# Layer-norm statistics with cast and square on swapped engines, and normalising two chunks per instruction

## Chip, cores, metric

The kernel runs on all 8 cores of one Trainium2 chip. Each core computes one of the eight sequences of 2048 tokens by itself; the cores exchange nothing. The metric is the device time of the slowest core in microseconds (us). A core has TensorE (matmul; PE in the profile), VectorE (DVE), ScalarE (ACT), GpSimd (POOL) and SyncE (SP), each with its own instruction queue, which it works off in order.

## What is computed

One macaron layer: half a mixture-of-experts feed-forward, linear attention, and the same half feed-forward again, each behind a layer normalisation without weights and each added to x. Cut to what matters:

```python
def _layernorm(x, axis=-1, eps=1e-5):
    m = jnp.mean(x, axis=axis, keepdims=True)
    v = jnp.var(x, axis=axis, keepdims=True)
    return (x - m) / jnp.sqrt(v + eps)

x = x + 0.5 * _L0_ffn_ref(_layernorm(x), ...)
x = x + _L0_attn_ref(_layernorm(x), ...)
x = x + 0.5 * _L0_ffn_ref(_layernorm(x), ...)
```

x is (8, 2048, 1024) in float32. The feed-forward has 16 experts of width 512 (the best two of them per token) and a shared expert of width 2048; it is computed densely, as 20 experts of width 512.

## The kernel before

x lies in SBUF for the whole run as `x_sb`, 128 partitions by NC = 8 blocks of features by 2048 tokens, in float32. The tokens are cut into NT = 4 tiles of TS = 512. One piece of 128 features by 512 tokens, `xs(kc, t)`, is called a chunk here: there are 8 chunks (kc = 0 to 7) in each of 4 token tiles (t). The normalised x goes to `xn` in bf16, in the same layout.

A layer normalisation (`plan_ln`) is planned three times: for the first feed-forward, for attention, and for the second feed-forward. Features lie across partitions, so the sums over them are matmuls with a column of ones (`onec_bf`). It has three parts.

*Statistics, `stats(t)`.* For each chunk ScalarE casts x to bf16 into one half of `t2` (L337; the halves `t2a` and `t2b` alternate), GpSimd multiplies that half with itself into one half of `t1` (L340), and TensorE sums the cast (L343) into PSUM bank `pb[t]` and the square (L348) into `pb[4 + t]`. A half is written again only when its readers are done.

*Row arithmetic, `rowmath(t)`.* VectorE makes mean and variance of the sums (L356 to L362), ScalarE takes the square root (L364), VectorE the reciprocal (L366) and the product with the mean (L368), ScalarE casts both rows to bf16 (L371, L373).

*Normalising, `bca_mm(t)` and `bca_xn(t)`.* TensorE spreads the two rows over 128 partitions (L379, L382), ScalarE copies the shift to SBUF as `bsb` (L388); for each chunk VectorE multiplies x with the scale from PSUM into a half of `t2` (L393), and the shift is added into `xn` (L397) by VectorE for even kc and by GpSimd for odd kc.

The order of the work is that in which the program is written: every operation is appended to its engine's queue, and waits on semaphores are derived from what it reads and writes. `plan_ln` writes stats(0), stats(1), rowmath(0), stats(2), rowmath(1), stats(3), rowmath(2), rowmath(3). So the ScalarE operations of rowmath(0) stand in its queue between those of stats(1) and stats(2), and stats(2) waits there behind them. The normalising of a tile t comes later, ahead of that tile's first use: of the router (L427) and expert 0 in a feed-forward, of the K and V projections (L646) in attention. The loads of the weight slabs (L515, L516, L521) are issued from GpSimd's queue, those of expert 0 and 1 behind all of `stats`.

After the normalisation a feed-forward runs 20 experts by 4 token tiles: gate (L558) and up (L576) matmuls of 32 each, Silu on ScalarE (L581), two multiplies on VectorE (L584, L587), and down matmuls (L534), whose result VectorE adds to x (L539).

Of the kernel before, what the change touches and what calls it, by code (L numbers as in the profile page):

```python
# [16 lines left out]
NC = D // 128  # L17
# [173 lines left out]
def build(n_experts=NE_ALL, do_f1=True, do_attn=True, do_f2=True):  # L191
# [20 lines left out]
    with ExitStack() as ctx:  # L212
        def sb(name, shape, dtype=F32):
            return ctx.enter_context(nc.sbuf_tensor(name, shape, dtype))
# [5 lines left out]
        t1 = sb("t1", [128, 2, TS], BF16)  # L220
        t2 = sb("t2", [128, 2 * TS], BF16)
        w_sb = sb("w_sb", [128, TS])
# [49 lines left out]
        def xs(kc, t):  # L272
            return x_sb[:, kc, t * TS:(t + 1) * TS]

        def xns(kc, t):
            return xn[:, kc, t * TS:(t + 1) * TS]
# [54 lines left out]
        def plan_ln(tag):  # L331
            def stats(t):
                for kc in range(NC):
                    par = kc % 2
                    tk = ("t2a",) if par == 0 else ("t2b",)
                    sl = slice(0, TS) if par == 0 else slice(TS, 2 * TS)
                    P.op("act", lambda e, kc=kc, t=t, sl=sl: e.activation(  # L337
                        t2[:, sl], xs(kc, t), AF.Copy),
                        reads=[("x", kc, t)], writes=[tk])
                    P.op("pool", lambda e, kc=kc, sl=sl, par=par: e.tensor_mul(  # L340
                        t1[:, par, :], t2[:, sl], t2[:, sl]),
                        reads=[tk], writes=[("t1", par)])
                    P.op("pe", lambda e, kc=kc, t=t, sl=sl: e.matmul(  # L343
# [42 lines left out]
            def bca_xn(t):  # L386
                ba, bb = t, 4 + t
                P.op("act", lambda e, bb=bb: e.activation(bsb[:, :], pb[bb][:, :], AF.Copy),  # L388
                     reads=[("pb", bb)], writes=[("bsb",)])
                for kc in range(NC):  # L390
                    tk = ("t2a",) if kc % 2 == 0 else ("t2b",)
                    sl = slice(0, TS) if kc % 2 == 0 else slice(TS, 2 * TS)
                    P.op("dve", lambda e, kc=kc, t=t, ba=ba, sl=sl: e.tensor_mul(  # L393
                        t2[:, sl], xs(kc, t), pb[ba][:, :]),
                        reads=[("x", kc, t), ("pb", ba)], writes=[tk])
                    P.op("dve" if kc % 2 == 0 else "pool",
                         lambda e, kc=kc, t=t, sl=sl: e.tensor_add(  # L397
                             xns(kc, t), t2[:, sl], bsb[:, :]),
                         reads=[tk, ("bsb",)], writes=[("xn", kc, t)])

# [498 lines left out]
```

How the kernel before makes its waits and increments, by code:

```python
                def run(e):  # L178
                    for item in prog:
                        if item[0] == "wait":
                            e.wait_ge(sems[item[1]], item[2])
                        else:
                            inst = item[1](e)
                            for semkey, n in item[2]:
                                inst.then_inc(sems[semkey], n)
```

## Time and profile before

| what | us |
|---|---|
| runs of the kernel | 4328.67 and 4693.44 |
| their median | 4511.05 |
| the profiled execution | 4329.26 |
| its span, first to last instruction on the slowest core | 4327.6 |
| TensorE busy in the span | 3936.7 (91%) |
| VectorE, ScalarE, GpSimd busy | 2084.1, 760.8, 298.7 |

Busy is the time in which an engine executes; a busy TensorE is not TensorE at its peak. The granted clock is TensorE's, as a share of full speed. A row of the timeline has the start, the time from the first start to the last end, engine, line, operation, what it writes and reads, how many instructions were merged, and in square brackets how long the engine had been idle before and what ended that wait.

### The profile page before, as it was taken

Reading aid. Unit: us, or ns where it says so; the run is one execution under the profiler, and the core shown is the slowest. Engines: PE = TensorE matmul, PEld = TensorE weight load, DVE = VectorE, ACT = ScalarE, POOL = GpSimd, SP = SyncE. Lnnn points to the kernel's source line nnn. Section 1 sums busy time; section 2 is a strip of 40 time slices with the busy share of each in tenths; the row PEclk is TensorE's granted clock in tenths of the full one; section 3 lists DMA queues with packets and bytes.
Section 4 is the critical chain, followed back from the end, with each engine's and each line's share of the span. In section 5 each row is a group of like instructions: output and inputs, shape, how many; then the busy total and the mean of one; then the engine's idle time right before and its main releaser. Section 6 shows DMA issues by size and latency. Waiting matters only on the chain.

```text
span 4327.6 us, 50607 instructions; the slowest of 8 cores (4324.2 to 4327.6 us)
## 1 busy us (share of the span) xinstructions
PE 3936.7 (91%) x17496; PEld 1591.7 (37%) x17496; DVE 2084.1 (48%) x3233; ACT 760.8 (18%) x1345; POOL 298.7 (7%) x390
## 2 busy tenths in 40 slices
PE   3699999999999999986877569999999999999997
PEld 0234444444444444432322123444444444444442
DVE  3545554554455555554233454555554554455454
ACT  3111111111111111123443311111111111111110
POOL 5100000000000000012000410000000000000000
PEclk7799999999999999997888779999999999999998
DMA  6022222222223222310020302322232222221222
GB/s 127 1 30 42 37 40 30 34 45 40 30 30 49 40 30 30 49 30 10 1 30 0 49 1 30 49 39 30 30 44 35 39 30 36 43 40 30 30 30 88
DMA packets 119479, 154.28 MB, mean 36 GB/s; under 512 B 3520, under 2 KB 93632, under 8 KB 118208
## 3 DMA queue, kind: packets, MB, share of 16 engines
q0 software_dynamic: 113744, 134.27, 21.2%
q1 hardware_dynamic: 3408, 12.59, 0.9%
q10 hardware_dynamic: 2080, 4.19, 0.3%
q8 instruction: 147, 2.41, 0.2%
q14 instruction: 100, 0.82, 0.1%
HBM read 276.91 MB, written 8.39 MB: 66 GB/s over the span
## 4 chain that ended last, share of the span: by engine, by line
PE 86%; DVE 5%; issue 4%; ACT 2%; POOL 1%; DMA 1%; DVEq 0%; ACTq 0%; POOLq 0%; SPq 0%
PE pb L534 27%; PE pb L576 26%; PE pb L558 25%; PE pb L825 1%; PE pb L657 1%; PE pb L646 1%; PE pb L567 1%; DVE t L393 1%; DVE rows L366 1%; POOL t L340 1%; DMA x_sb<-x_T 1%; DVE xn L397 1%; ACT t L760 0%; ACT t L764 0%; DVE x_sb L539 0%
## 5 line engine op out<-in xcount | busy, mean ns | idle before, releaser
L534 PE MATMUL pb<-h_w,slab 128*128 128x512 bf16 x5120 | 1211.1, 378 | 41.8 <-DVE x_sb L539 4.6
L558 PE MATMUL pb<-xn,slab 128*128 128x512 bf16 x5120 | 1226.4, 383 | 0.0
L576 PE MATMUL pb<-xn,slab 128*128 128x512 bf16 x5120 | 1224.6, 382 | 0.0
L584 DVE TENSOR_TENSOR scr<-sg,w_sb 128x512 f32<-128x512 bf16 x640 | 443.1, 692 | 1277.9 <-ACT sg L581 1277.9
L539 DVE TENSOR_TENSOR x_sb<-x_sb,pb 128x512 f32<-128x512 f32 x1280 | 881.0, 688 | 345.3 <-PE pb L534 343.9
L558 PEld LDWEIGHTS pb<-xn,slab 128*128 128x128 bf16 x5120 | 504.6, 99 | 615.2 <-issue 22.9
L534 PEld LDWEIGHTS pb<-h_w,slab 128*128 128x128 bf16 x5120 | 433.5, 96 | 793.6 <-issue 413.5
L576 PEld LDWEIGHTS pb<-xn,slab 128*128 128x128 bf16 x5120 | 490.5, 98 | 611.9 <-issue 51.2
L581 ACT ACTIVATE sg<-pb 128x512 bf16<-128x512 f32 x640 | 381.2, 596 | 1316.0 <-PE pb L558 1316.0
L587 DVE TENSOR_TENSOR h_w<-scr,pb 128x512 bf16<-128x512 f32 x640 | 440.5, 688 | 162.8 <-PE pb L576 133.2
L572 ACT ACTIVATE w_sb<-pb 128x512 f32<-128x512 f32 x160 | 95.6, 597 | 1653.6 <-PE pb L567 1653.6
L515 POOL DMA_DIRECT2D slab<-WegT x32 | 28.7, 895 | 1479.2 <-PE pb L558 1479.2
L340 POOL TENSOR_TENSOR t<-t 128x512 bf16<-128x512 bf16 x96 | 105.2, 1116 | 285.7 <-ACT t L337 282.5
L646 PE MATMUL pb<-slab,xn 128*128 128x512 bf16 x256 | 68.6, 406 | 39.3 <-DVE t L393 19.6
L427 PE MATMUL pb<-wg_sb,xn 128*128 128x17 bf16 x256 | 16.3, 175 | 93.1 <-POOL xn L397 55.5
L343 PE MATMUL pb<-t,onec_bf 128*1 128x512 bf16 x96 | 48.6, 506 | 53.6 <-ACT t L337 53.6
L521 POOL DMA_DIRECT2D slab<-WedT x32 | 24.1, 754 | 860.1 <-PE pb L534 860.1
L397 POOL TENSOR_TENSOR xn<-t,bsb 128x512 bf16<-128x512 bf16 x48 | 55.2, 1150 | 348.7 <-DVE t L393 348.7
L348 PE MATMUL pb<-t,onec_bf 128*1 128x512 bf16 x96 | 45.5, 474 | 34.9 <-POOL t L340 34.7
L676 DVE TENSOR_TENSOR Ksch<-t 128x512 bf16<-128x512 bf16 x32 | 13.6, 425 | 127.2 <-ACT t L673 127.2
L337 ACT ACTIVATE t<-x_sb 128x512 bf16<-128x512 f32 x96 | 59.0, 626 | 78.3 <-PE pb L343 41.5
L366 DVE RECIPROCAL rows<-rows 1x512 f32<-1x512 f32 x12 | 40.1, 3341 | 59.0 <-ACT rows L364 59.0
(116 smaller groups left out, 1137.4 us busy)
## 6 DMA issues: line engine op xcount, KB each, us to landing
slab<-WegT POOLq DMA_DIRECT2D x32, 1024.0 KB, 11.5
slab<-WeuT POOLq DMA_DIRECT2D x32, 1024.0 KB, 15.8
slab<-WedT POOLq DMA_DIRECT2D x32, 1024.0 KB, 9.4
slab<-WsgT POOLq DMA_DIRECT2D x8, 1024.0 KB, 11.5
slab<-WsuT POOLq DMA_DIRECT2D x8, 1024.0 KB, 15.5
slab<-WsdT POOLq DMA_DIRECT2D x8, 1024.0 KB, 9.4
out_T<-x_sb SPq DMA_DIRECT2D x1, 8192.0 KB, 24.6
x_sb<-x_T ACTq DMA_DIRECT2D x2, 2048.0 KB, 25.7
```

Of the source, the lines that this page charges most:

```text
L340: P.op("pool", lambda e, kc=kc, sl=sl, par=par: e.tensor_mul(t1[:, par, :], t2[:, sl], t2[:, sl]), reads=[tk], writes=[("t1", par)])
L366: P.op("dve", lambda e: e.reciprocal(R(1), R(2)), reads=[("rows", 2)], writes=[("rows", 1)])
L397: lambda e, kc=kc, t=t, sl=sl: e.tensor_add(xns(kc, t), t2[:, sl], bsb[:, :]),
L534: P.op("pe", lambda e, kc=kc, oc=oc, bd=bd, par=par: e.matmul(pb[bd][:, :], slab_d(4, kc, oc), h_w[:, par, kc, :], start=(kc == 0), stop=( ...
L539: P.op("dve", lambda e, oc=oc, t=t_d, bd=bd: e.tensor_add(xs(oc, t), xs(oc, t), pb[bd][:, :]), reads=[("pb", bd), ("x", oc, t_d)], writes= ...
L558: P.op("pe", lambda e, sg_i=sg_i, kc=kc, hc=hc, t=t, bg=bg: e.matmul(pb[bg][:, :], slab_g(sg_i, kc, hc), xns(kc, t), start=(kc == 0), stop ...
L572: P.op("act", lambda e, bw_b=bw_b: e.activation(w_sb[:, :], pb[bw_b][:, :], AF.Copy), reads=[("pb", bw_b)], writes=[("wsb",)])
L576: P.op("pe", lambda e, su_i=su_i, kc=kc, hc=hc, t=t, bu=bu: e.matmul(pb[bu][:, :], slab_g(su_i, kc, hc), xns(kc, t), start=(kc == 0), stop ...
L581: P.op("act", lambda e, hc=hc, bg=bg: e.activation(sg[:, hc % 2, :], pb[bg][:, :], AF.Silu), reads=[("pb", bg)], writes=[("sg", hc % 2)])
L584: P.op("dve", lambda e, hc=hc: e.tensor_mul(t2f[:, :], sg[:, hc % 2, :], w_sb[:, :]), reads=[("sg", hc % 2), ("wsb",)], writes=[("scr32",)])
L587: P.op("dve", lambda e, hc=hc, bu=bu, par=par: e.tensor_mul(h_w[:, par, hc, :], t2f[:, :], pb[bu][:, :]), reads=[("scr32",), ("pb", bu)], ...
L646: P.op("pe", lambda e, kc=kc, sch=sch, n=n, bK=bK: e.matmul(pb[bK][:, :], xn[:, kc, sch * 128:(sch + 1) * 128], slab[n][:, kc * 512:(kc + ...
```

## The change

In `stats`, GpSimd now casts x to bf16 (`tensor_copy`, still L337) and ScalarE squares x itself (activation Square, L340); both read x, neither reads the other's result. The two matmuls stay as they are.

In `bca_xn`, the loop runs over four pairs of chunks. One multiply takes two chunks, one add takes two chunks; the scale in PSUM and the shift in SBUF are read twice by an access pattern with a step of 0. Pairs 0 and 2 are added by VectorE, pairs 1 and 3 by GpSimd. `t2` becomes twice as long: pairs 0 and 2 use its first half (keys `t2a`, `t2b`), pairs 1 and 3 its second half (`t2c`). The lines behind `bca_xn` move down by 7, and the multiply and the add inside it are at L395 and L401.

```diff
-        t2 = sb("t2", [128, 2 * TS], BF16)
+        t2 = sb("t2", [128, 4 * TS], BF16)
...
-                    P.op("act", lambda e, kc=kc, t=t, sl=sl: e.activation(
-                        t2[:, sl], xs(kc, t), AF.Copy),
+                    P.op("pool", lambda e, kc=kc, t=t, sl=sl: e.tensor_copy(
+                        t2[:, sl], xs(kc, t)),
                         reads=[("x", kc, t)], writes=[tk])
-                    P.op("pool", lambda e, kc=kc, sl=sl, par=par: e.tensor_mul(
-                        t1[:, par, :], t2[:, sl], t2[:, sl]),
-                        reads=[tk], writes=[("t1", par)])
+                    P.op("act", lambda e, kc=kc, t=t, par=par: e.activation(
+                        t1[:, par, :], xs(kc, t), AF.Square),
+                        reads=[("x", kc, t)], writes=[("t1", par)])
...
-                for kc in range(NC):
-                    tk = ("t2a",) if kc % 2 == 0 else ("t2b",)
-                    sl = slice(0, TS) if kc % 2 == 0 else slice(TS, 2 * TS)
-                    P.op("dve", lambda e, kc=kc, t=t, ba=ba, sl=sl: e.tensor_mul(
-                        t2[:, sl], xs(kc, t), pb[ba][:, :]),
-                        reads=[("x", kc, t), ("pb", ba)], writes=[tk])
-                    P.op("dve" if kc % 2 == 0 else "pool",
-                         lambda e, kc=kc, t=t, sl=sl: e.tensor_add(
-                             xns(kc, t), t2[:, sl], bsb[:, :]),
-                         reads=[tk, ("bsb",)], writes=[("xn", kc, t)])
+                t2v = t2[:, :].rearrange("p (a b) -> p a b", b=TS)
+                for k2 in range(NC // 2):
+                    kc = 2 * k2
+                    p2 = k2 % 2
+                    tks = [("t2a",), ("t2b",)] if p2 == 0 else [("t2c",)]
+                    P.op("dve", lambda e, kc=kc, t=t, ba=ba, p2=p2: e.tensor_mul(
+                        t2v[:, 2 * p2:2 * p2 + 2, :],
+                        x_sb[:, kc:kc + 2, t * TS:(t + 1) * TS],
+                        bass.AP(pb[ba], 0, [[TS, 128], [0, 2], [1, TS]])),
+                        reads=[("x", kc, t), ("x", kc + 1, t), ("pb", ba)], writes=tks)
+                    P.op("dve" if p2 == 0 else "pool",
+                         lambda e, kc=kc, t=t, p2=p2: e.tensor_add(
+                             xn[:, kc:kc + 2, t * TS:(t + 1) * TS],
+                             t2v[:, 2 * p2:2 * p2 + 2, :],
+                             bass.AP(bsb, 0, [[TS, 128], [0, 2], [1, TS]])),
+                         reads=tks + [("bsb",)],
+                         writes=[("xn", kc, t), ("xn", kc + 1, t)])
```

GpSimd's queue in the statistics of the first normalisation, before. sem_act is ScalarE's semaphore, sem_pe TensorE's, sem_pool its own; esel is a constant made at the start, slab0 and slab2 are weight buffers:

```order
L321 AFFINE_SELECT esel<-esel 16x1024 [waits sem_pool]
L340 TENSOR_TENSOR t1<-t2 128x512 [waits sem_act] x2
L340 TENSOR_TENSOR t1<-t2 128x512 [waits sem_act,sem_pe,sem_pool] x30
L515 DMA slab0<-WegT 128x8x512
L516 DMA slab2<-WeuT 128x8x512
```

The same place in GpSimd's queue after the change (sem_dma_x0 and sem_dma_x1 stand for the loads of x for t=0 and t=1):

```order
L321 AFFINE_SELECT esel<-esel 16x1024 [waits sem_pool]
L337 CAST t2<-x_sb 128x512 [waits sem_dma_x0]
L337 CAST t2<-x_sb 128x512
L337 CAST t2<-x_sb 128x512 [waits sem_pe,sem_pool] x6
L337 CAST t2<-x_sb 128x512 [waits sem_dma_x1,sem_pe,sem_pool]
L337 CAST t2<-x_sb 128x512 [waits sem_pe,sem_pool] x7
```

The squarings that waited for ScalarE are gone from the queue, and casts that wait only for the loads of x and for TensorE stand in their place.

VectorE's queue in the normalising of t=0 in the first feed-forward, before (pb0 holds the scale):

```order
L393 TENSOR_TENSOR t2<-x_sb,pb0 128x512 [waits sem_dma_x0,sem_pe,sem_pool]
L397 TENSOR_TENSOR xn<-t2,bsb 128x512 [waits sem_act,sem_dve]
L393 TENSOR_TENSOR t2<-x_sb,pb0 128x512 [waits sem_pool]
L393 TENSOR_TENSOR t2<-x_sb,pb0 128x512 [waits sem_dve]
L397 TENSOR_TENSOR xn<-t2,bsb 128x512 [waits sem_dve]
L393 TENSOR_TENSOR t2<-x_sb,pb0 128x512 [waits sem_pool]
```

VectorE's queue at the same place after the change, down to the first reduction of the router (gcol):

```order
L395 TENSOR_TENSOR t2<-x_sb,pb0 128x1024 [waits sem_dma_x0,sem_pe,sem_pool]
L401 TENSOR_TENSOR xn<-t2,bsb 128x2x512 [waits sem_act,sem_dve]
L395 TENSOR_TENSOR t2<-x_sb,pb0 128x1024
L395 TENSOR_TENSOR t2<-x_sb,pb0 128x1024 [waits sem_dve]
L401 TENSOR_TENSOR xn<-t2,bsb 128x2x512 [waits sem_dve]
L395 TENSOR_TENSOR t2<-x_sb,pb0 128x1024 [waits sem_pool]
L444 TENSOR_REDUCE gcol<-pb6 128x1 [waits sem_pe]
```

Eight multiplies and four adds have become four and two of double length; of VectorE's waits for GpSimd inside the group one is left, ahead of the last multiply.

## Rows read from the trace of the kernel before

**Rows 1.** Stretches: length; PE, PEld, DVE, ACT, POOL busy; clock; DMA share, GB/s.

```profile
0.00:94.00 94.00, 30.92 (x99) 6.71 (x100) 37.57 (x37) 28.82 (x46) 55.90 (x62) 0.74 0.55 121
...
2500.00:4300.00 1800.00, 1740.29 (x7804) 719.29 (x7804) 908.30 (x1408) 246.19 (x442) 64.36 (x101) 0.98 0.22 33
```

**Rows 2.** The chain of waits that ended last, shares of the span by line.

```profile
PE pb L534 27%; PE pb L576 26%; PE pb L558 25%; PE pb L825 1%; PE pb L657 1%; PE pb L646 1%; PE pb L567 1%; DVE t L393 1%; DVE rows L366 1%; POOL t L340 1%; DMA x_sb<-x_T 1%; DVE xn L397 1%; ACT t L760 0%; ACT t L764 0%; DVE x_sb L539 0%
```

**Rows 3.** Groups of the statistics: busy us, mean ns; idle before, and what ended it.

```profile
L340 POOL TENSOR_TENSOR t<-t 128x512 bf16<-128x512 bf16 x96 | 105.2, 1116 | 285.7 <-ACT t L337 282.5
...
L337 ACT ACTIVATE t<-x_sb 128x512 bf16<-128x512 f32 x96 | 59.0, 626 | 78.3 <-PE pb L343 41.5
```

**Rows 4.** Timeline of stats(2) in the first normalisation.

```profile
46.76 1.13 ACT L337 ACTIVATE t<-x_sb 128x512 bf16<-128x512 f32 x2
...
47.51 0.59 PE L343 MATMUL pb<-t,onec_bf 128*1 128x512 bf16 x1 [4.47 <-ACT t L337]
...
51.67 0.59 PE L348 MATMUL pb<-t,onec_bf 128*1 128x512 bf16 x1
...
52.05 0.63 PE L343 MATMUL pb<-t,onec_bf 128*1 128x512 bf16 x1
...
55.39 0.70 ACT L364 ACTIVATE rows<-rows,c_eps 1x512 f32<-1x512 f32 x1
...
56.27 3.34 DVE L366 RECIPROCAL rows<-rows 1x512 f32<-1x512 f32 x1 [6.64 <-ACT rows L364]
```

**Rows 5.** Groups on GpSimd with one input.

```profile
L314 POOL TENSOR_SCALAR_AFFINE_SELECT e_rows<-e_rows 32x2560 bf16<-32x2560 bf16 x1 | 2.5, 2460 | 0.2 <-POOL e_rows L313 0.2
...
L283 POOL TENSOR_SCALAR_AFFINE_SELECT ident<-ident 128x128 f32<-128x128 f32 x1 | 0.3, 292 | 0.2 <-POOL ident L282 0.2
```

**Rows 6.** Timeline, ScalarE in the first normalisation: t=0, t=1, first and third Sqrt.

```profile
18.39 1.28 ACT L337 ACT_TABLE_LOAD   x1 [18.39 <-DMA x_sb<-x_T]
...
32.43 1.15 ACT L337 ACTIVATE t<-x_sb 128x512 bf16<-128x512 f32 x2 [4.95 <-DMA x_sb<-x_T]
...
41.12 0.70 ACT L364 ACTIVATE rows<-rows,c_eps 1x512 f32<-1x512 f32 x1
...
69.88 0.71 ACT L364 ACTIVATE rows<-rows,c_eps 1x512 f32<-1x512 f32 x1
```

**Rows 7.** Timeline of the last normalisation: chunks of t=0 and t=1, first and third Sqrt.

```profile
2399.72 1.15 ACT L337 ACTIVATE t<-x_sb 128x512 bf16<-128x512 f32 x2 [14.63 <-PE pb L343]
...
2402.79 0.38 PE L348 MATMUL pb<-t,onec_bf 128*1 128x512 bf16 x1 [0.41 <-POOL t L340]
...
2414.38 1.28 ACT L364 ACT_TABLE_LOAD   x1
...
2444.46 0.70 ACT L364 ACTIVATE rows<-rows,c_eps 1x512 f32<-1x512 f32 x1
```

**Rows 8.** Timeline of the normalising of t=1 in the first feed-forward.

```profile
120.90 0.68 DVE L393 TENSOR_TENSOR t<-x_sb,pb 128x512 bf16<-128x512 f32 x1
121.68 0.43 DVE L397 TENSOR_TENSOR xn<-t,bsb 128x512 bf16<-128x512 bf16 x1
122.02 1.28 DVE L393 TENSOR_TENSOR t<-x_sb,pb 128x512 bf16<-128x512 f32 x2
...
122.85 1.15 POOL L397 TENSOR_TENSOR xn<-t,bsb 128x512 bf16<-128x512 bf16 x1 [21.69 <-DVE t L393]
123.41 0.88 DVE L397 TENSOR_TENSOR xn<-t,bsb 128x512 bf16<-128x512 bf16 x1
...
129.37 1.15 POOL L397 TENSOR_TENSOR xn<-t,bsb 128x512 bf16<-128x512 bf16 x1 [1.02 <-DVE t L393]
...
131.59 0.42 DVE L437 TENSOR_REDUCE gcol<-pb 128x1 f32<-128x16 f32 x4 [2.36 <-PE pb L427]
```

**Rows 9.** Timeline of VectorE, the normalising of t=0 in attention.

```profile
1986.05 0.43 DVE L397 TENSOR_TENSOR xn<-t,bsb 128x512 bf16<-128x512 bf16 x1 [0.77 <-ACT bsb L388]
...
1992.92 0.68 DVE L393 TENSOR_TENSOR t<-x_sb,pb 128x512 bf16<-128x512 f32 x1
```

## Prediction

> **What bounds the kernel now.** I read the stretches first [rows 1]. From 2500 to 4300 us, in the second feed-forward block, TensorE is busy 1740 of 1800 us at a granted clock of 0.98; the first 94 us, which are the first layer normalisation, have it busy 31 us at 0.74. The chain of waits [rows 2] says the same: three lines of large matmuls hold 78% of the span, and of the lines that the change touches L393 and L340 hold about 1% each and L397 less than 1%. So the change can only buy time in the three normalisations, where TensorE waits, and a gain over 2% (87 us) would be nearly all of what the first of them lasts.
>
> The groups [rows 3] name the pair that sets the pace there: 96 squarings on GpSimd at 1.116 us and 96 casts on ScalarE at 0.626 us. Before the change they stand in series for each chunk (a chunk is 128x512 of x, one kc of one t), and GpSimd is the slower. The timeline shows how this reaches the end [rows 4]. ScalarE works through the eight chunks of t=2 from 46.76 to 55.39 us, only then runs Sqrt for t=1, VectorE's reciprocal follows (3.34 us), and ScalarE, which sits in order, takes up t=3 only behind the two copies after that reciprocal. One such round is eight chunks plus a fixed tail that the change leaves alone. The eight chunks took 8.63 us.
>
> **Statistics: what is removed and added.** Removed: 96 casts on ScalarE and 96 two-input squarings on GpSimd. Added: 96 casts on GpSimd and 96 Squares on ScalarE, each from x directly, so neither waits for the other; they meet at TensorE, whose order for each chunk stays cast sum, square sum. I take a Square at the cast's 0.63 us (same engine, input and output shapes).
>
> The unknown is a GpSimd cast of 128x512, f32 to bf16, which this trace does not hold. Its one-input operations [rows 5] take 2.46 us for 2560 elements and 0.29 us for 128: a slope of 0.89 ns and 0.18 us fixed, so 0.63 us for 512. The lower end is the slope alone, 0.46 us; the next row up is the two-input squaring, 1.12 us [rows 3]; 2.08 us, near twice that, is my upper end, should f32 input halve its rate. I take 0.63 us, because the cast reads one tensor as those rows do.
>
> A round after the change, counted from the moment ScalarE turns to t=2. GpSimd has cast ahead during the reciprocal. The first Square ends at 0.63; hand-off to TensorE is 0.12 (the first of the pair from 46.76 ends at 47.39, the matmul starts at 47.51 [rows 4]). At the lower clock level (matmuls of 0.59 us) TensorE gives one every 0.42 us (the ends of the two at 51.67 and 52.05 are 0.42 apart), so 0.84 us a chunk. The first square sum ends at 1.34, the sixth at 1.34 + 5 x 0.84 = 5.54; its half of the buffer is then free for the eighth Square, which (0.15 later, the hand-off that VectorE and GpSimd show when x is normalised, further down) runs from 5.69 to 6.32. Gain 8.63 - 6.32 = 2.3 us a round, two rounds in each normalisation. Were the clock at its upper level throughout (0.38 us matmuls), two chunks would take 0.63 + 0.12 + 0.38 + 0.15 = 1.28 us and the round 4.97 us: gain 3.7. I take 2.3, since the matmuls read above ran at the lower level.
>
> Before the rounds stand t=0 and t=1. In the first block x of t=0 lands at 18.4 and t=1 at 32.4 us [rows 6], so what is gained on t=0 is hidden behind that DMA; t=1 took 32.43 to 41.12, 8.69 us; counting as above but with the casts starting only then gives 6.7, gain 2.0. In the last normalisation both go through without a pause: ScalarE resumes at 2399.72 and reaches the Sqrt at 2414.38, 14.66 us for 14 chunks at the upper clock level [rows 7]. After: 14 chunks in 1.28 us pairs, 6 x 1.28 + 1.13 + 0.22 (the buffer now comes free one matmul later) = 9.03, gain 5.6. Attention's normalisation reads the same to a few tenths. Sum: 2.0 + 4.6 in the first, 5.6 + 4.6 in each other: 27.0 us. VectorE, next in line, has finished L356 to L362 for its t before the new Sqrt comes: it stood idle 6.64 us ahead of the reciprocal [rows 4]. The slab loads, queued on GpSimd behind the last cast, are issued earlier; that costs and brings nothing.
>
> The Trainium skill (GPSIMD Engine Reference, section 3.1, on elementwise cycle accounting) reports 769 ns for a tight 512-element loop. By that figure GpSimd paces the 14 chunks, the gain there is 3.9, and the estimate of the end is 4299 us; no run here shows it yet.
>
> **Normalising.** Eight multiplies, four VectorE adds and four GpSimd adds become four, two and two of twice the length, 12 times. I lay one out [rows 8]: a group lasts from 120.90 to 130.52 (129.37 + 1.15), 9.62 us. The fixed part of a VectorE instruction is about 0.08 us (four small reductions in 0.42). A double multiply is then 0.68 + 0.60 - 0.08 = 1.20, a double bf16 add 0.43 + 0.34 - 0.08 = 0.69, a double GpSimd add 2 x 1.15 - 0.18 = 2.12 (its fixed part from the one-input rows [rows 5]). The second VectorE add shows a lock: 0.88 us instead of 0.43, ending at 124.29, 0.29 after the GpSimd add beside it. From 0: multiply to 1.20, add 1.30 to 1.99, multiply to 3.10, GpSimd add 3.25 to 5.37, third multiply to 4.22, second add held until 5.37 and ending at 5.92, last multiply to 7.04, GpSimd add 7.19 to 9.31. Gain 0.31: VectorE is shorter, but GpSimd's tail is twice as long. For t=0, where the first add waits for bsb anyway, the gain is 0.83 (8.84 from that add on, 8.01 after); and in attention at t=0 TensorE starts on the last multiply (it ends at 1993.60, 7.55 after the add at 1986.05 [rows 9]; 5.74 after the change), gain 1.81. Sum: 2 x (0.83 + 0.93) + 1.81 + 0.93 = 6.3 us.
>
> Here the Trainium skill (SBUF — State Buffer, section "SBUF: two separate sides") says that VectorE reading two SBUF inputs and GpSimd hold the shared ports for a whole instruction, so the other is fully blocked. The rows agree (0.29 after the end). Were the port shared instead, the second add would take 0.69 x 0.88 / 0.43 = 1.41, 0.2 less in each group, 2.3 us in all.
>
> The bounds: if a double operation saves no fixed part at all, the 12 groups lose 2.4 us; if the operand that is read twice makes the double add run at the multiply's rate (1.20 for 0.69, twice a group) they lose 6.3 us.
>
> **Sum.** The profiled execution took 4329.3 us (1.7 beyond its span). It lies with the shorter of the two runs and 4.0% under their median, which I do not use. 4329.3 - 27.0 - 6.3 = 4296.0 us, with 4285 to 4308 as this case's own range (rounds at the upper clock, or the adds without gain).
>
> **The rivals.** *GpSimd casts at the pace of its squaring, 1.12 us.* For it: same engine and shape. Against: one input. The last of the 14 Squares needs the matmuls of the chunk two before it, whose cast is the 12th: 12 x 1.12 + 1.5 for the matmuls, hand-offs and the Square = 14.9, nothing gained there, nor at t=1 of the first block. In a round three casts stand in the path and the gain is 1.4. That is 7.8 instead of 27.0, so 4315 us.
>
> *GpSimd casts more slowly and becomes the bound: slower than before.* At 2.08 us it paces everything. By the same count, first block: 18.4 + 30 x 2.08 + 1.5 = 82.3 against the third Sqrt at 69.88 [rows 6], 12.4 lost. Last: 28 casts from 2399.7 and 1.5, 2459.4 against 2444.46 [rows 7], 14.9 lost; attention alike. 42.2 - 6.3 = 35.9 lost, 4365 us. Each 0.1 us of cast is 8.6 us here, so this decides from a cast of 1.66 us on, and passes 2% (4416 us) at 2.67 us. Against: the slope of the one-input rows is 0.89 ns an element [rows 5]. For: none of them has f32 in and bf16 out.
>
> *The double adds run at half rate*: all of it as forecast but 12.6 us worse, 4309 us. For: their second operand is one row set read twice. Against: its inner 512 elements are as dense as before.
>
> *The Square is no plain swap: it needs another activation table than Sqrt.* Before, casts and Sqrts alternate with one load at the start and none at 41.12 [rows 6]. If Square and Sqrt evicted each other, five loads of 1.28 us would stand in the path of the first normalisation and four more than now in each other one, 16.7 us: 4313 us. No row shows a Square.
>
> **How the numbers follow.** Forecast 0.56, pace of the squaring 0.17, half-rate adds 0.10, slow cast 0.09, tables 0.05, something unseen 0.03. The squaring's pace and half-rate adds together reach 4328, and 10 us unseen beside them 4338, so the range is 4280 to 4338 and leaves out the slow cast and some of the unseen. About 2% is what a measurement of this kernel can tell from no change. Faster than 4243 would take almost three times my gain: 0.02. Slower than 4416 takes a cast over 2.67 us: 0.03. The rest, 0.95, lies within 2%.
>
> **What would show it.** The GpSimd cast near 0.63 us, ahead of ScalarE at every round; ScalarE's eight Squares in 5 to 6.4 us; 14 chunks in about 9 us; a GpSimd pair add near 2.1 us with VectorE's second add ending 0.5 us behind it; the same tail from Sqrt on. A cast above 1.1 us, a table load ahead of each Square, or a group of the normalising longer than 10 us would prove the step wrong.

## The result and the profile after

The changed kernel takes 4291.07 to 4292.51 us, where the kernel before takes 4328.59 to 4329.17 us beside it. That is 37 us less, under 1%, so by 2% it counts as no change. The ratio of the compared runs is 0.9905 with a 95% interval of 0.9881 to 0.9929; runs in which one die's clock fell are left out of every comparison here, but for a few in which it fell only a little, of which one of the kernel before, at 4353.89 us, is in this ratio (0.9915 without it). The profiled execution took 4292.51 us, of which 4290.7 are its span. The forecast was 4296.0 us, 33.3 us less than before; 3.5 us of gain were not foreseen, and single terms are off by more than that, in opposite directions.

The page of the kernel after, its busy times and its chain of waits by line:

```profile
PE 3896.0 (91%) x17151; PEld 1588.4 (37%) x17496; DVE 2063.5 (48%) x3161; ACT 759.8 (18%) x1345; POOL 250.4 (6%) x366
...
PE pb L541 27%; PE pb L583 26%; PE pb L565 25%; PE pb L664 1%; PE pb L832 1%; PE pb L653 1%; PE pb L574 1%; DVE rows L366 1%; DVE t L395 1%; DMA x_sb<-x_T 1%; POOL xn L401 1%; ACT t L767 0%; PE pb L343 0%; DVE xn L401 0%; ACT t L771 0%
```

Beside [rows 2], the three large matmul lines still hold 78%, and the squaring, L340, is gone from the list. GpSimd's busy time fell from 298.7 to 250.4 us.

The groups that answer to [rows 3] (line, engine, operation, count, busy us, mean ns, idle time before), and those of the normalising:

```profile
L395 DVE TENSOR_TENSOR t<-x_sb,pb 128x1024 bf16<-128x1024 f32 x48 | 57.2, 1212 | 0.1
...
L337 POOL CAST t<-x_sb 128x512 bf16<-128x512 f32 x96 | 61.1, 652 | 297.9 <-PE pb L343 230.6
...
L401 POOL TENSOR_TENSOR xn<-t,bsb 128x1024 bf16<-128x1024 bf16 x24 | 50.8, 2116 | 352.8 <-DVE t L395 352.8
...
L340 ACT ACTIVATE t<-x_sb 128x512 bf16<-128x512 f32 x96 | 57.9, 626 | 52.4 <-PE pb L348 44.2
```

Four durations can be held against the prediction: the GpSimd cast has a mean of 0.65 us (0.63 taken), the Square 0.626 (0.63), the double multiply 1.21 (1.20), the double GpSimd add 2.12 (2.12).

Timeline of stats(2) in the first normalisation, after; it answers to [rows 4]:

```profile
44.78 1.13 ACT L340 ACTIVATE t<-x_sb 128x512 bf16<-128x512 f32 x2
...
46.22 0.63 ACT L340 ACTIVATE t<-x_sb 128x512 bf16<-128x512 f32 x1 [0.31 <-PE pb L348]
...
50.49 0.63 ACT L340 ACTIVATE t<-x_sb 128x512 bf16<-128x512 f32 x1 [0.22 <-PE pb L348]
50.61 0.63 PE L348 MATMUL pb<-t,onec_bf 128*1 128x512 bf16 x1
...
51.02 0.70 ACT L364 ACTIVATE rows<-rows,c_eps 1x512 f32<-1x512 f32 x1
...
51.46 0.38 PE L348 MATMUL pb<-t,onec_bf 128*1 128x512 bf16 x1
...
51.90 3.34 DVE L366 RECIPROCAL rows<-rows 1x512 f32<-1x512 f32 x1 [4.91 <-ACT rows L364]
```

The round that lasted 8.63 us is 51.02 - 44.78 = 6.24 us. The bracket behind the Squares names what sets the pace now: not GpSimd but TensorE's square sum, whose matmuls take 0.58 to 0.63 us at the lower clock level (granted clock 0.50 from 44.78 to 51.02). The tail from the Sqrt on, with its reciprocal of 3.34 us, is unchanged.

Timeline of the 14 chunks in the last normalisation, after; it answers to [rows 7]:

```profile
2378.35 1.15 ACT L340 ACTIVATE t<-x_sb 128x512 bf16<-128x512 f32 x2 [14.67 <-PE pb L348]
...
2379.56 1.18 POOL L337 CAST t<-x_sb 128x512 bf16<-128x512 f32 x2 [0.16 <-POOL t L337]
...
2380.32 0.38 PE L343 MATMUL pb<-t,onec_bf 128*1 128x512 bf16 x1 [0.18 <-POOL t L337]
...
2380.90 1.18 POOL L337 CAST t<-x_sb 128x512 bf16<-128x512 f32 x2 [0.16 <-POOL t L337]
...
2383.56 3.20 POOL L337 CAST t<-x_sb 128x512 bf16<-128x512 f32 x4 [0.16 <-POOL t L337]
...
2384.82 0.91 DVE L362 TENSOR_TENSOR rows<-rows 1x512 f32<-1x512 f32 x1
...
2386.03 0.63 ACT L340 ACTIVATE t<-x_sb 128x512 bf16<-128x512 f32 x1 [0.39 <-PE pb L348]
...
2388.25 1.28 ACT L364 ACT_TABLE_LOAD   x1
2389.54 0.72 ACT L364 ACTIVATE rows<-rows,c_eps 1x512 f32<-1x512 f32 x1
```

They took 2388.25 - 2378.35 = 9.90 us instead of 14.66, and 9.03 had been forecast. At the upper clock level (granted clock 1.00 in this stretch) the casts come in pairs of 1.18 us with 0.16 us between them, 1.34 us for two chunks. The bracket names GpSimd itself, but what a cast waits for is the cast two before it, which has long ended, and TensorE's sum of that cast, which frees the half of `t2`. So the pace is a loop through GpSimd and TensorE: 0.62 us of cast from 2379.56 on, 0.14 until its sum starts at 2380.32, 0.38 of sum, and 0.20 until the next cast into the same half at 2380.90 make the 1.34. Four casts took 3.20 us instead of 2.52 while VectorE's row arithmetic (L360, L362) read SBUF beside them.

Timeline of the normalising of t=1 in the first feed-forward, after; it answers to [rows 8]:

```profile
112.77 1.21 DVE L395 TENSOR_TENSOR t<-x_sb,pb 128x1024 bf16<-128x1024 f32 x1
114.09 0.69 DVE L401 TENSOR_TENSOR xn<-t,bsb 128x1024 bf16<-128x1024 bf16 x1
114.70 2.35 DVE L395 TENSOR_TENSOR t<-x_sb,pb 128x1024 bf16<-128x1024 f32 x2
...
116.06 2.12 POOL L401 TENSOR_TENSOR xn<-t,bsb 128x1024 bf16<-128x1024 bf16 x1 [23.18 <-DVE t L395]
117.15 1.58 DVE L401 TENSOR_TENSOR xn<-t,bsb 128x1024 bf16<-128x1024 bf16 x1
...
118.65 1.21 DVE L395 TENSOR_TENSOR t<-x_sb,pb 128x1024 bf16<-128x1024 f32 x1
...
120.00 2.12 POOL L401 TENSOR_TENSOR xn<-t,bsb 128x1024 bf16<-128x1024 bf16 x1 [1.82 <-DVE t L395]
```

The group lasts from 112.77 to 122.12, 9.35 us (9.31 forecast, 9.62 before). The second VectorE add begins at 117.15 and ends at 118.73, 0.55 us behind the end of the GpSimd add at 118.18, as the lock of the prediction has it.

Where the 37 us lie is read by holding the same instructions of the two timelines against each other (Sqrts L364, copies of the shift L388, first statistics matmul of a normalisation):

| stage | forecast | measured |
|---|---|---|
| first normalisation: to the Sqrt of t=0, two rounds | 2.0 + 2 x 2.3 | 1.97 + 2.40 + 2.84 |
| attention's: 14 chunks, two rounds | 5.6 + 2 x 2.3 | 4.60 + 2.61 + 2.99 |
| last: 14 chunks, two rounds | 5.6 + 2 x 2.3 | 4.60 + 2.73 + 2.62 |
| normalising, three times | 6.3 | about 4 |
| expert loops, from expert 1 on | 0 | 5.6 |

The last line had no term. In the kernel before, an iteration of the expert loop lasts 21.86 us, but 14 of them last 22.21; in the kernel after, none does. That is 14 x 0.35 = 4.9 of the 5.6 us, in a stretch that the change does not touch. There VectorE's add of the down projection to x (L539 before, L546 after) is at times late: before, 39 of these adds start after more than 0.45 us of idling instead of 0.17 or 0.41; after, none. (Six more stand in expert 0, between the normalisings; they are left out of this count and of those below.) The experiments had to settle two things: whether each half of the change is worth what its term says, and where the late adds went. They ran on three chips; the kernel before, which ran beside each, takes 4328.7, 4329.3 and 4329.5 us there at the median, so times of different runs can be held against each other to about 1 us.

### The profile page after: what moved, and what is told of

It is laid out like the page before. It is cut to its first block, busy times and chain, and to the rows that moved or that the text cites. A ratio compares the mean times of both kernels' runs of the same rounds, so it can differ in the third digit from the quotient of the medians.

```text
span 4290.7 us, 49901 instructions; the slowest of 8 cores (4286.9 to 4290.7 us)
## 1 busy us (share of the span) xinstructions
PE 3896.0 (91%) x17151; PEld 1588.4 (37%) x17496; DVE 2063.5 (48%) x3161; ACT 759.8 (18%) x1345; POOL 250.4 (6%) x366
## 4 chain that ended last, share of the span: by engine, by line
PE 88%; DVE 4%; issue 4%; ACT 2%; POOL 1%; DMA 1%; DVEq 0%; ACTq 0%; POOLq 0%; SPq 0%
PE pb L541 27%; PE pb L583 26%; PE pb L565 25%; PE pb L664 1%; PE pb L832 1%; PE pb L653 1%; PE pb L574 1%; DVE rows L366 1%; DVE t L395 1%; DMA x_sb<-x_T 1%; POOL xn L401 1%; ACT t L767 0%; PE pb L343 0%; DVE xn L401 0%; ACT t L771 0%
## 5 line engine op out<-in xcount | busy, mean ns | idle before, releaser
L541 PE MATMUL pb<-h_w,slab 128*128 128x512 bf16 x5016 | 1197.9, 378 | 45.3 <-DVE x_sb L546 4.7
L546 DVE TENSOR_TENSOR x_sb<-x_sb,pb 128x512 f32<-128x512 f32 x1280 | 881.0, 688 | 338.2 <-PE pb L541 337.3
L337 POOL CAST t<-x_sb 128x512 bf16<-128x512 f32 x96 | 61.1, 652 | 297.9 <-PE pb L343 230.6
L343 PE MATMUL pb<-t,onec_bf 128*1 128x512 bf16 x96 | 47.1, 491 | 31.7 <-POOL t L337 30.9
L401 POOL TENSOR_TENSOR xn<-t,bsb 128x1024 bf16<-128x1024 bf16 x24 | 50.8, 2116 | 352.8 <-DVE t L395 352.8
L574 PE MATMUL pb<-w_em,e_rows 32*128 32x512 bf16 x160 | 63.1, 395 | 4.7 <-ACT w_em L498 4.1
L340 ACT ACTIVATE t<-x_sb 128x512 bf16<-128x512 f32 x96 | 57.9, 626 | 52.4 <-PE pb L348 44.2
## 6 DMA issues: line engine op xcount, KB each, us to landing
slab<-WsgT POOLq DMA_DIRECT2D x8, 1024.0 KB, 11.5
```

What stands on the lines that cost most here:

```text
L337: P.op("pool", lambda e, kc=kc, t=t, sl=sl: e.tensor_copy(t2[:, sl], xs(kc, t)), reads=[("x", kc, t)], writes=[tk])
L401: lambda e, kc=kc, t=t, p2=p2: e.tensor_add(xn[:, kc:kc + 2, t * TS:(t + 1) * TS], t2v[:, 2 * p2:2 * p2 + 2, :], bass.AP(bsb, 0, [[TS, 128 ...
L541: P.op("pe", lambda e, kc=kc, oc=oc, bd=bd, par=par: e.matmul(pb[bd][:, :], slab_d(4, kc, oc), h_w[:, par, kc, :], start=(kc == 0), stop=( ...
L546: P.op("dve", lambda e, oc=oc, t=t_d, bd=bd: e.tensor_add(xs(oc, t), xs(oc, t), pb[bd][:, :]), reads=[("pb", bd), ("x", oc, t_d)], writes= ...
L574: P.op("pe", lambda e, e_i=e_i, t=t, bw_b=bw_b: e.matmul(pb[bw_b][:, :], e_rows[0:32, e_i * 128:(e_i + 1) * 128], w_em[0:32, t * TS:(t + 1 ...
```

## The experiments

### The statistics alone

The new `stats`, the old `bca_xn` and the old `t2`.

> The changed statistics with the old normalising. Theory: the swap of cast and square is worth the 28 us that the milestones of the two traces show (7.2, 10.2 and about 10.5 us), so 4301 us. VectorE's instructions are in number what they were before, so its late adds to x in the expert loops (idle over 0.48 us ahead of L539, 39 in the trace of before, none in that of after) are still there. Rival 1: the late adds went with the swap, because ScalarE and GpSimd are busy elsewhere; then they are gone here and the time is 4296 us. Rival 2: the swap is worth only what the prediction worked out, 27.0 us, and the rest of the gain belongs to the normalising: 4302 us, which this run tells from the theory by the milestones only.

Measured: 4303.70 to 4305.26 us, ratio 0.9932 (0.9901 to 0.9964). The 39 late adds are there, so rival 1 is out. The gain is 24.3 us, almost 4 under the theory and 3 under the 27.4 us that the table gives for the statistics (the theory's 10.5 us for the last block was half a us too much). All of the statistics show their gain (the rounds last 11.5 to 12.0 us from Sqrt to Sqrt, as in the kernel after), but some of it is lost later, where TensorE's granted clock is lower. In attention every core takes 47.9 us instead of 46.4 between the copies of the shift of t=1 and t=2: on the slowest core the same 210 matmuls are busy 41.4 us instead of 39.9, at a granted clock of 0.86 instead of 0.89, and the next stretch is 0.8 us longer in the same way. In the last normalisation the slowest core alone loses more: between the copies of the shift it takes 37.70 and 45.55 us where another core of the same run takes 36.00 and 44.72, and in 17 us of that stretch (from 26 us behind the last Sqrt on) the clock is 0.78 against 0.87 in the kernel before. Why the clock is lower there is not shown.

### The paired normalising alone

The new `bca_xn` and `t2`, the old `stats`.

> The changed normalising with the old statistics. Theory: two parts, about 4 us in the normalising itself (less than the 6.3 us of the prediction) and 5 us because VectorE has 24 instructions fewer in each layer normalisation, so that a regular late instruction of VectorE falls where it has slack: 4320 us, with no late add to x in the expert loops. Rival: the late adds have nothing to do with the number of instructions; they stay, and the time is 4325 us, or 4323 us if the normalising is worth all of the 6.3 us.

Measured: 4318.86 to 4320.45 us, ratio 0.997 (0.994 to 1.000), and not one late add. The theory holds: by the trace 5.5 us are gained in the expert loops, where no iteration is long, and 3.6 in the normalising. The two halves sum to 33 us, not 37; what the first run loses to TensorE's clock is the difference.

### VectorE's count as it was before

The changed kernel with 24 small instructions in each normalisation, six behind each group:

```diff
+                for _f in range(6):
+                    P.op("dve", lambda e: e.tensor_scalar_mul(fil[:, :], bq_sb[:, :], -1.0),
+                         reads=[("bq",)], writes=[("fil",)])
```

> The changed kernel with six small VectorE instructions (128x8, about 0.08 us each) behind the last multiply of each group of the normalising, where VectorE waits for the router or the projections: 24 in each layer normalisation, so VectorE's count is again that of before. Theory (the place of the late instruction goes by VectorE's count): the late adds to x come back, about 39 in the slowest core, and the time is 5 us above the changed kernel, 4297 us. Rival: the count plays no part; no late adds, and 4292 us (at most 1 us above if the small instructions are not hidden).

Measured: 4290.85 and 4291.30 us, no late adds. A miss: the number of VectorE's multiplies and adds does not place the late instruction.

### Eight instructions more in the kernel before

The same three lines with `range(8)`, only in the first feed-forward and only at t=0.

> The kernel before with eight small VectorE instructions (128x8) once, behind the last multiply of t=0 in the first feed-forward; nothing else changes. An iteration of the expert loop has 16 VectorE instructions, and 24 or 72 fewer shift the late one by half an iteration, as eight more do. Theory: the late adds to x vanish in both feed-forwards and the time falls by 5 us, to 4324 us, though work was only added. Rival: 4329 us with the late adds in place.

Measured: 4324.51 to 4325.21 us (one compared run at 4363), 4 us under the kernel before with work only added, and none of the 39 late adds is left. So the place in VectorE's stream does matter, though both this run and the one before it counted it wrongly: the built program has more in it than multiplies and adds, since every wait that does not fit beside another is an instruction too. The eight instructions are 15 with their waits, and an iteration has 40, not 16; that the late adds went was luck as far as the count goes. By the trace the expert loops are 6.2 us shorter than before, and attention, from its first copy of the shift on, is 3.0 us longer: from t=1 to t=3 the granted clock is 0.86 instead of 0.89 again, as in the statistics alone.

### One instruction more in each normalisation of the changed kernel

The same lines without the loop, at t=0.

> The changed kernel with one small VectorE instruction (128x8) in each layer normalisation, behind the last multiply of t=0: three instructions in all, 0.3 us of work that is hidden. The refill by 24 did not bring the late adds back, so the count of multiplies and adds alone does not place them. New theory: what counts is VectorE's whole instruction stream, its waits on semaphores among it, which are instructions of their own wherever they do not fit. An iteration of the expert loop has 40 of them and the late instruction comes every 128, so the places repeat after 16 iterations (350 us) and two programs have the same places when they differ by a multiple of 8. Counted so, the change shortens the stream by 49 ahead of the first expert loop and by 147 ahead of the second (no multiples of 8), the refill by 24 left 5 and 15 missing, and one more instruction here makes it 48 and 144. Theory: the late adds are back in both feed-forwards, about 39, and the time is 4 us above the changed kernel, 4296 us. Rival: the late adds went for another reason; none here, and 4292 us.

Measured: 4295.30 to 4295.61 us, 3.7 us more than the changed kernel for three instructions of 0.1 us, and 38 late adds in the slowest core. Timeline of that kernel in the second feed-forward (L584 copies the router weights once per iteration, L551 is the add to x, L546 the down projection):

```profile
3143.16 0.60 ACT L584 ACTIVATE w_sb<-pb 128x512 f32<-128x512 f32 x1 [10.80 <-PE pb L579]
...
3156.23 0.69 DVE L551 TENSOR_TENSOR x_sb<-x_sb,pb 128x512 f32<-128x512 f32 x1 [0.17 <-PE pb L546]
3157.44 1.44 DVE L551 TENSOR_TENSOR x_sb<-x_sb,pb 128x512 f32<-128x512 f32 x2 [0.53 <-PE pb L546]
3158.28 2.99 PE L546 MATMUL pb<-h_w,slab 128*128 128x512 bf16 x12 [0.19 <-DVE x_sb L551]
...
3165.37 0.60 ACT L584 ACTIVATE w_sb<-pb 128x512 f32<-128x512 f32 x1 [11.14 <-PE pb L579]
...
3187.23 0.60 ACT L584 ACTIVATE w_sb<-pb 128x512 f32<-128x512 f32 x1 [10.80 <-PE pb L579]
```

The bracket of the add at 3157.44 shows 0.53 us of idling and names L546, as that of every such add does; but 0.84 us later TensorE is the one that waits, 0.19 us for L551 where such waits are of 0.08 us in the next iteration, and this iteration lasts 22.21 us (3165.37 - 3143.16), the next 21.86. The theory holds. By the trace the expert loops are 5.4 us longer than in the changed kernel; the time is only 3.7 us longer since attention is 2.5 us shorter, at a granted clock of 0.89 in its first and third stretch between copies of the shift instead of 0.87 and 0.86.

### Every chunk cast twice

```diff
+                    P.op("pool", lambda e, kc=kc, t=t: e.tensor_copy(
+                        t2[:, 2 * TS:3 * TS], xs(kc, t)),
+                        reads=[("x", kc, t)], writes=[("t2c",)])
```

> The changed kernel with a second GpSimd cast of every chunk into a buffer that nothing reads, so GpSimd gives one useful cast every 1.25 us instead of every 0.62. Theory (the count of the prediction's rival of the cast at 1.12 us): the 14 chunks of attention and of the last normalisation then take 12 x 1.25 + 1.5 = 16.5 us instead of 9.9, t=1 of the first about 3.5 us more, and each of the six rounds 1.3 us more: 24 us in all, 4316 us. Rival: ScalarE and TensorE set the pace of the statistics and GpSimd has that much slack: within 3 us of the changed kernel, below 4295 us.

Measured: 4315.04 to 4316.39 us (one compared run at 4327.8), ratio 0.9976 (0.9962 to 0.9989): the time of the theory, and near the 4315 us of the prediction's rival for such a cast. But only part of it comes about as written, and that the time agrees is luck. Held against the kernel after by the traces, attention's 14 chunks cost 4.4 us and those of the last normalisation 10.3 (6.6 each in the theory), the six rounds 3.1 in all (7.8 in the theory), and 4.8 us lie in the expert loops, where 38 late adds are back: the buffer of the second cast puts one wait more into VectorE's stream in each normalisation, which makes it 48 and 144 shorter than before, multiples of 8. Timeline of ScalarE, VectorE and GpSimd at the end of the 14 chunks of the last normalisation (L340 is the second cast, L343 the Square, L363 and L365 are row arithmetic, L367 the Sqrt):

```profile
2388.43 1.90 ACT L343 ACTIVATE t<-x_sb 128x512 bf16<-128x512 f32 x3 [14.73 <-PE pb L351]
...
2396.28 11.53 DVE L363 TENSOR_TENSOR rows<-rows 1x512 f32<-1x512 f32 x1
...
2401.97 0.63 ACT L343 ACTIVATE t<-x_sb 128x512 bf16<-128x512 f32 x1 [0.49 <-PE pb L351]
...
2406.09 0.61 POOL L337 CAST t<-x_sb 128x512 bf16<-128x512 f32 x1
2406.65 0.61 POOL L340 CAST t<-x_sb 128x512 bf16<-128x512 f32 x1
...
2407.91 0.68 DVE L365 TENSOR_TENSOR rows<-rows 1x512 f32<-1x512 f32 x1
2408.66 1.28 ACT L367 ACT_TABLE_LOAD   x1 [6.07 <-DVE rows L365]
```

The 14 Squares end at 2402.60, 14.2 us after their start (casts come every 0.56 us back to back, so two take 1.12, and 12 x 1.12 + 1.5 is 14.9). The other 6.07 us before the Sqrt are VectorE's: its L363, which is L360 in the kernel after and takes 0.69 us there on average, lasts 11.53 us (another of the twelve 5.39) and ends 0.55 us after the end of the last cast of an unbroken row (2406.65 + 0.61 = 2407.26). A one-input GpSimd cast locks out a VectorE instruction with two SBUF inputs just as an add does, and a row of casts without a gap holds the lock from one to the next. In the kernel after the casts pause for 0.16 us after every second one, and VectorE gets in: no L360 or L362 takes more than 0.91 us there.

### All double adds on VectorE

```diff
-                    P.op("dve" if p2 == 0 else "pool",
+                    P.op("dve",
```

> The changed kernel with all four double adds of the normalising on VectorE, none on GpSimd. Theory: the GpSimd add (2.12 us, with the second VectorE add held back behind it) sets the end of a group; four multiplies of 1.21 and four adds of 0.69 in a row take 7.6 instead of 9.2 us, so 1.6 us less in each of 12 groups, 19 us in all: 4273 us, and 0.54 us of waiting behind GpSimd is gone from each second add. Counted as whole stream, VectorE is 41 and 126 instructions shorter than before, no multiples of 8: no late adds in the expert loops. Rival: only the groups of t=0 stand in TensorE's path, the others are hidden: 5 us less, 4287 us. Other rival: VectorE has no room, and it is slower than the changed kernel.

Measured: 4275.27 to 4276.43 us, ratio 0.9877 (0.986 to 0.9893), 16 us under the changed kernel: the groups of all four tiles are in TensorE's path, not those of t=0 alone. The group of VectorE's adds shows that nothing holds them back:

```profile
L401 DVE TENSOR_TENSOR xn<-t,bsb 128x1024 bf16<-128x1024 bf16 x48 | 33.2, 692 | 5.9 <-ACT bsb L388 1.0 <-DVE t L395 0.5
```

One point is a miss: the second feed-forward has 18 late adds where none were expected, so places other than multiples of 8 can hurt too. They make 9 iterations long, 3.2 us; with these the 16 us are the 19 of the theory.

### GpSimd's add first

In the order of VectorE's queue: multiply 0 (its add goes to GpSimd), multiply 1, multiply 2, add 1, multiply 3, add 2, add 3; pair 2 goes through `t1`.

```diff
+                mul(0)
+                add(0, "pool")
+                mul(1)
+                mul(2)
+                add(1, "dve")
+                mul(3)
+                add(2, "dve")
+                add(3, "dve")
```

> The changed kernel with the double adds in another order: GpSimd adds pair 0 while VectorE goes on multiplying (pairs 1 and 2), then VectorE adds pair 1, multiplies pair 3 and adds pairs 2 and 3; pair 2 goes through the buffer of the squares, which is free then. Theory: a multiply has one operand in PSUM and does not wait for GpSimd's add, so that add (2.12 us) is hidden entirely, and a group lasts four multiplies and three adds, 6.9 us, 2.4 us less than in the changed kernel: 29 us in 12 groups. VectorE's stream is 49 and 144 shorter than before; the second is a multiple of 8, so the late adds are gone from the first feed-forward and there in the second (some 20, 2 to 3 us): 4265 us. Rival: only the groups of t=0 are in TensorE's path: 4287 us. Rival on the late adds: none in either feed-forward, as in the changed kernel.

Measured: 4255.38 to 4257.41 us, ratio 0.9832 (0.9817 to 0.9846), with no late adds in the first feed-forward and 18 in the second, as the theory has it. Timeline of the normalising of t=1 in the first feed-forward (L398 multiply, L405 add, L456 first reduction of the router):

```profile
109.48 3.47 DVE L398 TENSOR_TENSOR t<-x_sb,pb 128x1024 bf16<-128x1024 f32 x3
110.84 2.12 POOL L405 TENSOR_TENSOR xn<-t,bsb 128x1024 bf16<-128x1024 bf16 x1 [21.22 <-DVE t L398]
112.88 0.68 DVE L405 TENSOR_TENSOR xn<-t,bsb 128x1024 bf16<-128x1024 bf16 x1
...
113.66 1.22 DVE L398 TENSOR_TENSOR t<-x_sb,pb 128x1024 bf16<-128x1024 f32 x1
...
114.80 1.29 DVE L405 TENSOR_TENSOR xn<-t,bsb 128x1024 bf16<-128x1024 bf16 x2
...
117.18 0.42 DVE L456 TENSOR_REDUCE gcol<-pb 128x1 f32<-128x16 f32 x4 [1.10 <-PE pb L446]
```

The GpSimd add lies beside multiplies all but wholly, three of which take 3.47 us here and are not slowed by it. The group takes 109.48 to 116.09, 6.6 us instead of 9.35. That is 2.7 us in 12 groups, 33 us, and 35 to 36 were measured, 9 us under the expected time. With the late adds counted in, 39 us are gained in the normalising. The nine stretches from one copy of the shift to the next are 2.7 to 3.6 us shorter than in the kernel after; the two that gain most, 3.6 and 3.5 us, are in attention, where the granted clock is 0.92 instead of 0.89 and 0.86. So part of the rest is TensorE's clock; the whole of it is not accounted for.

### The same without the late adds

One small instruction more, in the second feed-forward alone, and the kernel without it once more beside it.

```diff
+                if tag == "f2" and t == 0:
+                    P.op("dve", lambda e: e.tensor_scalar_mul(fil[:, :], bq_sb[:, :], -1.0),
+                         reads=[("bq",)], writes=[("fil",)])
```

> The order with GpSimd's add first, and one small VectorE instruction (128x8) more, behind the adds of t=0 in the second feed-forward alone. It makes VectorE's stream there 143 shorter than before instead of 144, which is no multiple of 8, and the same place modulo 8 as in the refill by 24, where no late add was seen. Theory: the 18 late adds of the second feed-forward go, and the time falls by 2 us though an instruction was added: 4254 us. Rival: the late adds stay, 4256 us.

> The order with GpSimd's add first once more, beside its variant with one more VectorE instruction in the second feed-forward, so that the two are compared on one chip. Theory: 4256 us again with 18 late adds in the second feed-forward, 2 us above the variant. Rival: no difference between the two beyond 0.5 us.

Measured: 4252.50 to 4253.40 us with the instruction, ratio 0.9823 (0.9808 to 0.9838), and 4255.17 to 4256.67 without it; with it no late add is left, without it there are 18. The 3 us are those of 9 long iterations of the second feed-forward (9 x 0.35). This is the fastest of all the kernels: 77 us under the kernel before, 39 under the change.

## Why the prediction was right, and where it was off

*What bounds the kernel.* Right for all of the gain that was forecast: it is in the three normalisations, and it is under 2%. That the change can buy time only there was not right: 5.6 us came in the expert loops. ([rows 2] has L397 at 1%, not below it; nothing hangs on that.)

*The GpSimd cast* was the unknown. The slope of the one-input rows [rows 5] gave 0.63 us, and a single cast takes 0.61 to 0.62. Both rivals with a slower cast fall with it: the cast at 1.12 us (4315 us) and the slow cast (4365 us), which by the prediction turns the gain into a loss from 1.66 us on. What the first of them would have cost was tried by casting twice.

*The rounds.* 6.32 us forecast, 5.86 to 6.24 measured in the six; they gave 16.2 us in place of 13.8. Of the difference 0.9 us come from the round that was read, whose 8.63 us are the shortest of six (up to 8.86 before). The other 1.4 are the step that matmuls come in at the lower clock level, which was a little too careful: the granted clock in the six is 0.50 to 0.61, and in the round shown the square sum behind the Sqrt, at 51.46, already takes 0.38 us.

*The 14 chunks.* 4.60 us instead of 5.6 each (4.76 if counted from ScalarE's first Square, as the forecast was): the mis-sized term. The step said that two chunks take 1.28 us, paced by TensorE and ScalarE, with GpSimd's cast ahead. But the cast is in a loop of the same kind, through its own two halves and TensorE's sum of the cast, and that loop takes 1.34 us: 0.4 us of the 0.9 that are missing. VectorE's row arithmetic beside the casts took the rest. The sentence on the Trainium skill (GPSIMD Engine Reference, section 3.1) had GpSimd's own rate as the pace here, 769 ns a chunk; the trace does not bear that out, as a cast takes 0.61 to 0.62 us and the loop sets the pace. That the statistics come to 27.4 us against 27.0 all the same is luck: 2.0 us too much at the 14 chunks and 2.4 too little in the rounds cancel.

*The normalising.* Forecast 6.3 us, measured about 4 by the milestones and 3.6 in the run with the pairs alone. The groups themselves came as laid out (9.35 us for t=1; 8.04 from the first add on for t=0, 8.01 forecast). The shortfall is in attention: 0.4 us instead of the 1.81 + 0.93 forecast. TensorE started there on the last multiply as laid out, but came to its upper clock level later. Timeline of attention at t=0, before, to be read behind [rows 9]:

```profile
1993.74 3.57 PE L646 MATMUL pb<-slab,xn 128*128 128x512 bf16 x8 [19.55 <-DVE t L393]
...
1997.79 2.10 PE L657 MATMUL pb<-slab,xn 128*128 128x512 bf16 x8
```

The same after, on core 1, since on the slowest core the record of the first of these matmuls is missing:

```profile
1962.32 0.69 DVE L401 TENSOR_TENSOR xn<-t,bsb 128x1024 bf16<-128x1024 bf16 x1 [0.24 <-ACT bsb L388]
...
1968.23 3.57 PE L653 MATMUL pb<-slab,xn 128*128 128x512 bf16 x8 [19.05 <-DVE t L395]
...
1972.27 2.69 PE L664 MATMUL pb<-slab,xn 128*128 128x512 bf16 x8
```

From the first add to the first matmul are 5.91 us instead of 7.69, a gain of 1.78. The eight matmuls of L664 (L657 before) then take 2.69 us instead of 2.10 (granted clock 0.59 in the first 7.0 us of matmuls, 0.65 in the first 6.4 before), and 1.15 us of the gain are left at the next copy of the shift. The three stretches behind it are 0.1 to 0.3 us longer instead of 0.31 shorter; in the one from t=2 to t=3 the granted clock is 0.86 instead of 0.89. That the clock stays as it was is what the sum took for granted.

*The lock.* The Trainium skill (SBUF — State Buffer, section "SBUF: two separate sides") calls the shared port an exclusive lock. The trace agrees: VectorE's second add, of twice the length, ends 0.55 us behind GpSimd's and takes 1.58 us with its wait, not the 1.41 of a shared port. The 11.53 us beside the row of casts say it more clearly.

*The rival with the tables* falls: the Square shares the table that the Sqrts use. The trace has three loads in all for L340 and L364, at 17.54, 1925.91 and 2388.25 us. *The double adds at half rate* fall as well, 0.69 us in the run where all are on VectorE.

*What had no term* is the 5.6 us in the expert loops: 27.4 us of statistics instead of 27.0, about 4 of normalising instead of 6.3, and 5.6 of an effect on instructions that the change does not name. That the total was off by only 3.5 us is luck in part.

*The range.* Of the two reasons given for its ends, rounds at the upper clock lead by the prediction's own sum to about 4288 us and not to 4285, and adds without gain to 4302; 4308 is the sum with half-rate adds. The measured time lies inside either way.

## What to carry to other kernels

Read what ends a group, not how long its engine is busy: halving the number of instructions gained about 4 us, because GpSimd's double add still stood last, while moving that add to the front gained 35 more. Put GpSimd work beside VectorE instructions that read PSUM, and leave gaps between GpSimd instructions where VectorE has two inputs in SBUF. A change of a few us in a stretch that was not edited can come from where the instruction stream is cut; one small instruction more or less tells whether it does. It can also come from TensorE's granted clock: in attention the same matmuls cost 2 to 3 us more or less from kernel to kernel here.

## What the runs showed of the hardware beyond what was expected

VectorE is late by about 0.35 us at regular places of its instruction stream. In the kernel before, the late adds of the first feed-forward come at 381.05, 447.85 and 449.82, and 517.72 us, then 350.2 us later again at 731.28, and so on: steps of 67 to 70 us, which is 3.2 iterations, with some hidden where VectorE waits anyway. The part of the page on DMA queues shows that instructions are loaded while the kernel runs (queue, kind, packets, MB, share), here after the change:

```profile
q8 instruction: 146, 2.39, 0.2%
q14 instruction: 99, 0.81, 0.1%
```

On q14 that is 8.2 KB a packet. The Trainium skill (Runtime: NRT & Kernel Launch, section "Instruction fetch mechanics") gives blocks of 16 KiB for 256 instructions, hence 64 bytes each, and calls the crossing of a block mostly hidden. The packets on q14 are half that size, and if the late adds are crossings, they are not hidden: 0.35 us in each of 14 iterations. By an estimate from the figure of the Trainium skill 8.2 KB are 128 instructions, at 40 to an iteration 3.2 iterations, which is the distance of the late adds. The trace of the kernel before has loads near them: a packet on q14 begins within 5 us of each of the 45, those of expert 0 included, and 0.63 to 0.67 us behind the start of eleven of them. A load that begins behind the start of a late add is not what that add waited for, and the kernel after has packets on q14 in steps of about 70 us too, without a late add. So that the late instruction is the first of a packet is argued from the distances and from the runs that moved it, and what VectorE waits for there is not shown. Counted in the built programs with the waits, by how many instructions VectorE's stream is longer than that of the kernel before, modulo 8: 0 and, in the second feed-forward of one kernel, 2 had late adds; 1, 3, 5 and 7 had none; 4 and 6 were not tried.
